# Distance attention on eight cores: turned tokens by way of DRAM, two stores and one load a sample, in place of sixteen transfers between partitions

## The edit

`turn` on SyncE's queue now stores the two halves of `tr` into a DRAM scratch tensor laid out as channels by tokens, waits until both stores have landed, and loads the whole of it once, read twice (a broadcast over the two copies), into `xt`. Each of the two load semaphores counts one transfer a round in place of sixteen; VectorE's next transpose into a `tr` buffer waits for the stores of its former contents.

```diff
--- before.py
+++ after.py
@@ -899,7 +899,6 @@
     QT = T // 4
     CV = C + 1
     SLOTS = 4
-    TURNS = 16
     MOM_AT = HT - C
     def sem(name):
         return sems.new(f"b_{name}")
@@ -957,6 +956,7 @@
     x2_loaded = [sem(f"x2_loaded{k}") for k in range(SLOTS)]
     t3_stored = [sem(f"t3_stored{h}") for h in range(2)]
     res_loaded = [sem(f"res_loaded{h}") for h in range(2)]
+    tr_stored = [sem(f"tr_stored{h}") for h in range(2)]
     xt_loaded = [sem(f"xt_loaded{h}") for h in range(2)]
     ahead_loaded = sem("ahead_loaded")
     dve_chain = sem("dve_chain")
@@ -1005,15 +1005,16 @@
 
         def turn(m):
 
+            place = d["turned"][m % 2]
             sp.wait_ge(S["turned"], m + 1)
             if m >= 2:
+                sp.wait_ge(xt_loaded[m % 2], 16 * (m // 2))
+            for b in range(2):
+                sp.dma_start(place[b * SIDE:(b + 1) * SIDE].rearrange("i (a x) -> a i x", a=4), tr[:, m % 2, b]).then_inc(tr_stored[m % 2], 16)
+            if m >= 2:
                 sp.wait_ge(S["s"], (m - 1) * KB)
-            for a in range(4):
-                for b in range(2):
-                    for copy in range(2):
-                        at = copy * C + b * SIDE
-                        sp.dma_start(xt[at:at + SIDE, m % 2, a * QT:(a + 1) * QT], tr[a * SIDE:(a + 1) * SIDE, m % 2, b])\
-                            .then_inc(xt_loaded[m % 2], 16)
+            sp.wait_ge(tr_stored[m % 2], 32 * (m // 2 + 1))
+            sp.dma_start(xt[:, m % 2], place.unsqueeze(0).broadcast_to([2, C, T])).then_inc(xt_loaded[m % 2], 16)
 
         def first_loads():
             load(0)
@@ -1151,7 +1152,7 @@
 
         def norm_products(m):
 
-            pe.wait_ge(xt_loaded[m % 2], 16 * TURNS * (m // 2 + 1))
+            pe.wait_ge(xt_loaded[m % 2], 16 * (m // 2 + 1))
             if m >= 2:
                 pe.wait_ge(S["t3"], m - 1)
             elif m == 0:
@@ -1344,7 +1345,7 @@
         def turned(m):
             dve.wait_ge(S["xn0"], m + 1)
             if m >= 2:
-                dve.wait_ge(xt_loaded[m % 2], 16 * TURNS * (m // 2))
+                dve.wait_ge(tr_stored[m % 2], 32 * (m // 2))
             dve.transpose(tr[:, m % 2].rearrange("p b (t n) -> p b n t", n=NT), xn[:, m % 3].rearrange("p n (b c) -> p b n c", b=2)).then_inc(S["turned"], 1)
 
         def products(m):
@@ -2716,7 +2717,7 @@
 def program(nc, d):
 
     d = dict(d, out=d["out"].rearrange("b y x c -> b (y x) c"))
-    scratch = {"x1": ([2, 2, P, NT * C], F32), "x2": ([ALL, P, NT * C], F32), "t3": ([OWN, T, C], F32),
+    scratch = {"x1": ([2, 2, P, NT * C], F32), "x2": ([ALL, P, NT * C], F32), "t3": ([OWN, T, C], F32), "turned": ([2, C, T], F32),
                "bounce": ([2, 2, 3, C, T], BF16), "bounce_max": ([2, 3 * 4 * NT, P], BF16)}
     for n, (s, dt) in scratch.items():
         d[n] = nc.dram_tensor(f"{n}_scratch", s, dt, kind="Internal").ap()
```

## What the kernel has to compute

```python
rotated = jnp.einsum('bsd,de->bse', inputs, rot)
entangled = jnp.einsum('bsd,de->bse', inputs, ent)
Q = jnp.einsum('bsd,ed->bse', rotated, Wq)
K = jnp.einsum('bsd,ed->bse', entangled, Wk)
V = jnp.einsum('bsd,ed->bse', inputs, Wv)
q2 = jnp.sum(Q * Q, axis=-1)
k2 = jnp.sum(K * K, axis=-1)
qk = jnp.einsum('bqd,bkd->bqk', Q, K)
dist2 = q2[:, :, None] + k2[:, None, :] - 2.0 * qk
scores = jnp.exp(-GAMMA * dist2)
attn = jax.nn.softmax(scores, axis=-1)
return jnp.einsum('bqk,bkd->bqd', attn, V)
```

## Where the time went without the edit

| what | value |
|---|---|
| time, median of 3 (lowest, highest) | 1776.06 us (1771.5, 1862.51) |
| profiled execution: its time, its span | 1769.69 us, 1767.9 us |
| spans of the eight cores | 1755.3 to 1767.9 us |
| mean granted clock of the cores | 0.935 to 0.940 |
| TensorE matmul busy | 1545.0 us (87%) |
| ScalarE busy | 948.3 us (54%) |
| VectorE busy | 1000.3 us (57%) |
| GpSimd busy | 523.7 us (30%) |
| DMA: packets, bytes, mean rate | 141226, 109.93 MB, 62 GB/s |

### Profiler output for the unedited kernel

One profiled execution on the slowest core, in us unless ns is written; L12 is line 12 of the kernel. 1 busy time (PEld: TensorE's weight loads), 2 busy tenths in 40 slices (PEclk: granted clock), 3 DMA queues, 4 the chain that ended last, 5 costly groups with the idle time before them and its releaser, 6 DMA issues. The chain is left out here.

```text
span 1767.9 us, 50124 instructions; the slowest of 8 cores (1755.3 to 1767.9 us)
## 1 busy us (share of the span) xinstructions
PE 1545.0 (87%) x21404; PEld 906.3 (51%) x21404; DVE 1000.3 (57%) x2846; ACT 948.3 (54%) x1300; POOL 523.7 (30%) x400
## 2 busy tenths in 40 slices
PE   3899999999999587898889898899875889987998
PEld 1666666666666333443444343444363245545997
DVE  5576677677674444555456555555433867524544
ACT  1243443343343286787777788778732056644553
POOL 1135434534534433334445333433201001000000
PEclk9899999999999798999999999999976589988999
DMA  6442343334222022223342222211003333000001
GB/s 176 101 114 81 83 108 94 85 96 110 73 61 79 25 56 53 68 57 76 86 132 53 50 56 53 63 49 46 17 1 73 49 56 56 2 1 12 4 4 26
DMA packets 141226, 109.93 MB, mean 62 GB/s; under 512 B 98236, under 2 KB 116924, under 8 KB 139452
## 3 DMA queue, kind: packets, MB, share of 16 engines
q1 hardware_dynamic: 141000, 106.68, 24.3%
HBM read 67.72 MB, written 22.12 MB: 51 GB/s over the span
## 5 line engine op out<-in xcount | busy, mean ns | idle before, releaser
L1289 ACT ACTIVATE b_e<-b_scores,b_k 128x1024 f32<-128x1024 f32 x256 | 272.6, 1111 | 150.5 <-PE b_scores L1186 121.6
L1186 PE MATMUL b_scores<-b_y,b_xt 64*64 64x512 f32 x2048 | 270.1, 646 | 1.9 <-DVE b_y L1360 1.5
L1297 ACT ACTIVATE b_e<-b_e 128x1024 f32<-128x1024 f32 x256 | 256.0, 1054 | 0.0
L1199 PE MATMUL b_attn<-b_e,b_xn 64*64 64x512 f32 x2048 | 242.9, 589 | 0.0
L1071 POOL TENSOR_TENSOR b_sc<-b_sc,b_minus_half 128x8 f32<-128x8 f32 x64 | 105.3, 1645 | 408.0 <-DVE b_sc L1338 408.0
L1186 PEld LDWEIGHTS b_scores<-b_y,b_xt 64*64 64x64 f32 x2048 | 102.8, 201 | 97.5 <-issue 70.9
L1199 PEld LDWEIGHTS b_attn<-b_e,b_xn 64*64 64x64 f32 x2048 | 77.4, 133 | 123.1 <-issue 103.4
L2272 DVE TENSOR_REDUCE c_top<-c_rows 128x1 f32<-128x512 f32 (+3 forms) x192 | 102.1, 554 | 49.7 <-PE c_rows L1927 31.3
L2168 ACT ACTIVATE c_p<-c_keys 128x512 f32<-128x512 f32 (+3 forms) x192 | 89.8, 491 | 69.8 <-PE c_keys L1946 44.4
L1162 PE MATMUL b_work<-b_xt,b_w_z 64*64 64x256 f32 x512 | 44.4, 472 | 87.0 <-DMA b_xt<-b_tr 87.0
L1352 DVE TENSOR_TENSOR b_prod<-b_work,b_xt 128x1024 f32<-128x1024 f32 x32 | 39.2, 1224 | 119.0 <-PE b_work L1162 119.0
(11 more groups left out here) (326 smaller groups left out, 3052.1 us busy)
## 6 DMA issues: line engine op xcount, KB each, us to landing
a_land<-x_cf_dram SPq DMA_DIRECT2D x32, 512.0 KB, 7.9
x_scratch<-a_x1w SPq DMA_DIRECT2D x64, 256.0 KB, 2.0
b_xt<-b_tr SPq DMA_DIRECT2D x512, 32.0 KB, 1.9
a_xr<-x_half_dram SPq DMA_DIRECT2D x16, 512.0 KB, 9.3
a_xh<-x_scratch SPq DMA_DIRECT2D x128, 64.0 KB, 2.5
b_x2in<-x_scratch SPq DMA_DIRECT2D x32, 256.0 KB, 3.0
b_x2res<-x_scratch SPq DMA_DIRECT2D x32, 256.0 KB, 3.5
r_m_in<-stu_m_dram SPq DMA_DIRECT2D x4, 1024.0 KB, 5.3
```

The lines of the kernel that those rows point to most:

```text
L1186: t = pe.matmul(scores[cols, kb % 2, h * HT:(h + 1) * HT], by_tile(rows, m)[:, kb, cols], y[rows, m % 2, :], start=True, stop=True)
L1199: t = pe.matmul(attn[cols, a, :], xn[rows, m % 3, kb, :], e2[rows, kb % 4, h * HT:(h + 1) * HT], start=(kb == 0), stop=(kb == KB - 1))
L1289: act.activation(e1[:, kb % 4], scores[:, kb % 2], ACT.Exp, bias=k2[:, m % 2, kb:kb + 1]).then_inc(S["e1"], 1)
L1297: act.activation(e2[:, kb % 4], e1[:, kb % 4], ACT.Exp).then_inc(S["e2"], 1)
```

## Timing with the edit

Slower: a run takes 12.2% more time than it did.

| what | before | after |
|---|---|---|
| time, median (lowest, highest; runs) | 1774.16 us (1771.5, 1862.51; 4) | 1991.3 us (1987.68, 2070.68; 4) |
| ratio to before, 95% interval | | 1.1223 [1.1191, 1.1254] |
| profiled span, slowest core | 1767.9 us | 1989.6 us |
| TensorE matmul busy | 1545.0 us | 1624.7 us |
| first to last norm products | 606.8 to 1248.0 us | 609.3 to 1468.6 us |

What follows compares the result with a forecast made beforehand. The sample period of the distance attention, stopped by late tokens, was to fall from 20.5 to 17.7 us: 2.8 us 31 times is 87 us, taken as 84, so 1692 us, between 1665 and 1730.

Steps and rivals of the forecast that it cites:

- Once a round TensorE stops for the turned tokens, and the queue's sixteen issues set when they come: At the norm products, the matrix engine stops 3.23 us a sample, 87.0 us in all; issuing the sixteen transfers fills 11.07 us.
- A load of 512 KB takes the 4.3 us of a constants' load of that size: In the new DRAM round trip, loading the turned tokens back takes 4.3 us, like the constants' load of 512 KB.
- A store lands in 2.0 us, as the convolution's stores do: In the new DRAM round trip, ahead of the load, a store of turned tokens lands in about 2.0 us.
- The chain is 7.0 to 8.5 us: Stores and load in series: 0.7 + 2.0 + 4.3 with some waking, 7.0 to 8.5 us, tokens by about 918 or 919.
- The round falls towards 17.2 us, and 17.7 is likely, as the work ahead of the transpose leaves no slack: In the distance attention, the period between samples falls from 20.5 to 17.7 us, saving 2.8 us 31 times.
- The way to the other side: a load of 7.9 us through eight cores' traffic, 1826 us: In the DRAM round trip, load 7.9 us, stores 3.5, chain 14 with queueing, kernel about 1826 us; slower had chance 0.04.
- Matmuls behind a stop run slower: At the norm products, the sixteen matmuls after the stop took 1.61 us against 1.09, contained in the 20.5 us period.

## Review

### Why the prediction was wrong

It forecast 1692 us, 84 us faster, and the kernel took 1991.3, 217 us slower. The main cause is the shape of the new load: its source begins with a dimension of 2 (the broadcast over two copies), and the transfer ran at 53 GB/s and a DMA share of 0.13, as much as 2 of 16 engines, and took 13.4 us from its issue to the norm products. With the broadcast replaced by two plain loads of 64 rows, same bytes, the kernel took 1727.3 us. With those two loads given a leading dimension of 2 by one unused row in DRAM, and no broadcast, the four cores whose mean clock (0.88 to 0.89) was about that of the changed kernel were back at 2019 to 2022 us (1977 to 1990 in the changed kernel) and the load at 15.1. In both kernels the share was 0.13, where 2 of 16 would be 0.125, with two DMA packets in flight for 95% and 94% of the windows shown. How a transfer's shape sets its engines, beyond the shapes run here, was not shown.

Point by point:

- *Once a round TensorE stops for the turned tokens, and the queue's sixteen issues set when they come.* Right. With one store and four loads (DMA share 0.70 and 0.89 in the windows above), eleven issues fewer, that wait fell from 87.0 to 13.7 us and the kernel to 1683.6 us.
- *A load of 512 KB takes the 4.3 us of a constants' load of that size.* The step that failed, and the one that decides the outcome. The two transfers had the same bytes and not the same outer dimension: 128 rows there, 2 copies here. The load took 13.4 us. With two plain loads it was 4.7, so the 4.3 was a fair price for a load with sixteen or more packets in flight (88% of the time from 896 to 898 us).
- *A store lands in 2.0 us, as the convolution's stores do.* Failed in the same way, by less. The convolution's store has 128 rows outermost; these two have 4 on the DRAM side, and ran at a share of 0.26, as much as about 4 of 16 engines. Stores to load took 4.87 us where 2.7 had been reckoned. A single store of 128 rows took 2.07, and that edit, with the loads split in four, was worth 44 us.
- *The chain is 7.0 to 8.5 us.* From the first store's issue to the norm products it was 18.3 us (896.42 to 914.68) and 20.2 in the next round. With one store of 128 rows and four loads of 32 rows it was 7.0 in the round shown (878.36 to 885.37).
- *The round falls towards 17.2 us, and 17.7 is likely, as the work ahead of the transpose leaves no slack.* It rose to 27.9 (886.81 to 914.68). The round is a closed loop: norm products, projection, transpose, stores, load, and the norm products of the next round. In the kernel before about 7 us of a round lie between the norm products and the transpose, and about 13 between the transpose and the next norm products; in the changed one about 8 and over 19. With one store of 128 rows and four loads, rounds of 17.05 us show (868.74 to 885.79), and the mean is 17.6; this part of the model held, and the forecast of 1692 us was met within 9 us by that kernel (1683.6), not by this one.
- *The way to the other side: a load of 7.9 us through eight cores' traffic, 1826 us.* The right step was doubted, for the wrong reason. With two plain loads the eight cores moved the same traffic and the loads landed in 4.0 us.
- *Matmuls behind a stop run slower.* The prediction saw it (1.61 us against 1.09 for the same sixteen) and left it out of the price of the other side. It was a small part. Taken over the rounds between 620 and 1180 us, as medians of each core, the way from the norm products to the next transpose grew from 6.6 to 7.2 us to 7.7 to 8.2, and the way from that transpose to the next norm products from 13.0 to 13.4 us to 19.3 to 19.8. Of the 7 us that a round gained, about 1 lies ahead of the transpose, where the matmuls behind the stop run slower, and 6 are the tokens' way.

The busy times of the profiled core say more than that, 77 us of slower matmuls, and they mislead. Two windows, the first of the kernel before, the second of the changed one (the granted clock is the third number from the end):

```profile
700.00:1200.00 500.00, 444.65 (x5717) 204.13 (x5712) 276.08 (x1181) 391.92 (x396) 193.22 (x155) 0.96 0.26 67
```

```profile
700.00:1200.00 500.00, 384.17 (x4160) 159.72 (x4156) 195.49 (x868) 287.96 (x287) 148.96 (x118) 0.76 0.23 62
```

The 0.76 is of core 1. Core 0 had 0.78, and the other six cores of the same run 0.82 to 0.85. On core 2 the weighing ran at 589 ns a matmul, as in the kernel before, where core 1 had 628, and its round was no shorter for it, 29.87 us (913.63 to 943.50) against 29.59 (914.68 to 944.27); it waited longer:

```profile
943.50 1.98 PE L1163 MATMUL b_work<-b_xt,b_w_z 64*64 64x256 f32 x16 [10.35 <-DMA b_xt<-turned_scratch]
```

Core 1 has the same norm products at 944.27 us, behind 6.89 us of idle time. So a slower matmul between the transpose and the norm products was paid out of the wait. That the lower clock on all cores follows from the longer stops is argued from pairs of traces (0.96 to 0.97 in the kernel before, 0.82 to 0.85 on six cores here, 0.99 on the profiled core with one store and four loads, 700 to 1150 us). No run held the stops and changed the clock.

### What to carry to other kernels

Price a transfer by a row whose outermost dimension is like its own, on both sides, not by one of the same bytes. Here a load with 2 outermost (a broadcast, or two halves with a gap) ran at a DMA share of 0.13, and stores with 4 outermost at 0.26; a 2 or a 4 written in front of rows without a gap cost nothing (1734 and 1733 us beside 1727). The sign in a profile was a low, flat DMA share (0.13 at 53 GB/s, 0.26 at 80) while something waited. In a closed loop, add up the loop's own parts and not the busy times of one engine: matmuls that run while the loop waits for a transfer can slow down and cost nothing (628 ns a weighing matmul in a round of 29.59 us, 589 in one of 29.87). Here the slower matmuls that counted were those between the stop and the next transpose, with about 1 us a round.

### What the runs showed of the hardware

- About 53 GB/s was moved at a DMA share of 0.13, with two packets in flight, all of them the narrow load's, and 80 GB/s at 0.26, with mostly four, under the two stores. In the kernel before, 4 us with larger loads (923 to 927 us) moved 315 GB/s at a share of 0.93.
- Transfers issued behind the narrow load landed late although they kept their own shape: `b_x2in`, 256 KB, 9.5 us in place of 3.0, and 3.2 with two plain loads.
- For the narrow loads the profile gives no time to landing (`b_xt` has none in the changed kernel and in the one with the gap, and 4.0 us with two plain loads). The time had to be read from the issue and the waiter.
- Behind the stop that ended at 914.68 us the granted clock was 0.51 for 5 us, and sixteen norm products took 1.98 us; without a stop they took 1.05 (885.79 us, one store and four loads).
- From 925.5 to 927.5 us, with TensorE busy throughout, the granted clock of core 1 was still 0.81. That doesn't follow from the stop: core 2 of the same run had just stopped for 7.62 us, longer than core 1's 4.96, and had 1.00 from 924 to 928 us, busy throughout. Cores 0 and 1 alone show 628 ns for the mean weighing matmul, the other six 589. What keeps the clock of these two at 0.81 wasn't tried.
